# Attention groups in a decoder layer: one operand transfer for four heads, and key blocks added on GpSimd before the sums

**Profile.** One profiled execution on the slowest core, in us unless ns is written; L12 is line 12 of the kernel. 1 busy time (PEld: TensorE's weight loads), 2 busy tenths in 40 slices (PEclk: granted clock), 3 DMA queues, 4 the chain that ended last, 5 costly groups with the idle time before them and its releaser, 6 DMA issues. The chain is left out here.

```text
span 1245.1 us, 15061 instructions
## 1 busy us (share of the span) xinstructions
PE 1019.1 (82%) x4370; PEld 548.1 (44%) x4371; DVE 457.6 (37%) x869; ACT 313.4 (25%) x596; POOL 263.9 (21%) x303
## 2 busy tenths in 40 slices
PE   4688868889697896976794499956988899999994
PEld 2244434445343453533353388843433344444441
DVE  3444235454464544533355433326465200000000
ACT  1122213222132221222231333312411132332321
POOL 2501112111121111211122200015025222222222
PEclk9787889889897899988897699987999999999997
DMA  7511231122311222123312333423337545554542
GB/s 263 152 36 45 77 93 54 23 63 63 80 59 55 63 63 78 48 68 97 97 63 97 99 130 118 160 68 105 135 150 272 186 83 92 94 90 90 92 87 34
DMA packets 55805, 118.97 MB, mean 96 GB/s; under 512 B 11216, under 2 KB 11216, under 8 KB 53968
## 3 DMA queue, kind: packets, MB, share of 16 engines
q1 hardware_dynamic: 33456, 64.11, 17.9%
q0 software_dynamic: 11216, 29.76, 11.1%
q10 hardware_dynamic: 11088, 24.52, 5.6%
HBM read 47.18 MB, written 50.07 MB: 78 GB/s over the span
## 5 line engine op out<-in xcount | busy, mean ns | idle before, releaser
L448 DVE TENSOR_REDUCE negmax<-maxima 128x1 f32<-128x384 f32 (+3 forms) x176 | 110.0, 640 | 234.6 <-PE maxima L755 233.8
L596 ACT ACTIVATE PT<-scoresT 128x512 f32<-128x512 f32 (+1 forms) x176 | 98.4, 559 | 383.8 <-PE scoresT L779 380.6
L777 PE MATMUL scoresT<-QT,KT 97*128 97x128 f32 (+3 forms) x512 | 182.8, 468 | 9.0 <-DMA QT<-negs 9.0
L753 PE MATMUL maxima<-KT,QT 96*128 96x128 f32 (+3 forms) x256 | 92.4, 433 | 100.8 <-issue 63.6
L1187 PE MATMUL c_H<-w,c_xT 128*128 x312 | 143.7, 603 | 2.8 <-issue 1.5
L753 PEld LDWEIGHTS maxima<-KT,QT 96*128 96x128 f32 x256 | 50.5, 227 | 156.6 <-issue 97.2
L777 PEld LDWEIGHTS scoresT<-QT,KT 97*128 97x128 f32 x512 | 87.0, 202 | 73.3 <-issue 48.1
L1242 DVE TENSOR_TENSOR c_a<-c_H,c_sil 128x256 f32<-128x256 f32 x51 | 21.6, 423 | 226.8 <-ACT c_sil L1223 226.8
L1187 PE MATMUL c_Y<-w,c_aT 128*128 (+1 forms) x204 | 96.2, 594 | 1.7 <-ACT c_aT L1229 0.9
L1187 PEld LDWEIGHTS c_H<-w,c_xT 128*128 128x128 f32 x312 | 56.1, 189 | 66.2 <-issue 66.0
L273 POOL TENSOR_TENSOR rEO<-rot 128x512 f32<-128x512 f32 x16 | 20.3, 1269 | 304.7 <-DVE rot L432 304.7
(11 more groups left out here) (224 smaller groups left out, 1503.4 us busy)
## 6 DMA issues: line engine op xcount, KB each, us to landing
xn<-xs_c SPq DMA_DIRECT2D x39, 288.0 KB, 3.5
xs_c<-pad ACTq DMA_DIRECT2D x36, 288.0 KB, 3.3
QT<-rEO SPq DMA_DIRECT2D x128, 64.0 KB, 2.6
w<-in_w SPq DMA_DIRECT2D x8, 1024.0 KB, 5.3
xn<-xs_b SPq DMA_DIRECT2D x19, 256.0 KB, 2.6
ys_b<-xn ACTq DMA_DIRECT2D x19, 256.0 KB, 2.0
xs_b<-pad ACTq DMA_DIRECT2D x18, 256.0 KB, 3.6
w<-in_w SPq DMA_DIRECT2D x9, 512.0 KB, 3.6
```

The source lines that it names most:

```text
L448: v.tensor_reduce(out=negmax[:, block_, heads[0]:heads[0] + n], in_=MX[i % 2][:, 0:n * w].rearrange("p (h k) -> p h k", h=n), axis=AX.X, o ...
L596: a.activation(PT[j][:, heads[0]:heads[-1] + 1, :], ST[i % 2][:, 0:len(heads) * w].rearrange("p (h q) -> p h q", q=w), ACT.Exp).then_inc(s ...
L753: te.matmul(ps[:, x * w:(x + 1) * w], QT[0:QK, slot, block_ * P:w].bitcast(F32R), KT[0:QK, slot, 0:w].bitcast(F32R), start=(x == 0), stop= ...
L777: te.matmul(ps[:, x * w:(x + 1) * w], KT[0:QROW + 1, slot, j * P:(j + 1) * P], QT[0:QROW + 1, slot, j * P:], start=(x == 0), stop=False)
```

**Starting point.**

| what | value |
|---|---|
| time, median of 3 runs | 1254.67 us (1248.72 to 1258.32) |
| the profiled execution | 1247.43 us, span 1245.1 us |
| busy in the span: PE, DVE, ACT, POOL | 1019.1, 457.6, 313.4, 263.9 us |
| maxima products (L753), all 256 | 92.4 us busy, 100.8 us of idle time ahead of them |
| granted TensorE clock, 300 to 330 us | 1.00 |
| granted clock, 335 to 340, 340 to 345, 345 to 350 us | 0.50, 0.50, 0.92 |
| PE busy, 330 to 335, 335 to 340 us | 0.00, 0.00 us |
| two 512-column score products (L777), at 300.86 and at 343.24 us | 1.02 and 1.92 us |

**Task.**

```python
q = x @ Wqa @ Wqb                                  # (4, 512, 16 heads, 96)
q_nope, q_pe = q[..., :32], q[..., 32:]
ckv = x @ Wkva
kv = (ckv[..., :128] @ Wkvb).reshape(b, n, 16, 64) # k_nope, v: 32 each
k_pe = rope(ckv[..., 128:])                        # 64, shared by the heads
qf = concatenate([q_nope, rope(q_pe)])
kf = concatenate([k_nope, k_pe])
scores = where(causal, einsum('bnhd,bmhd->bhnm', qf, kf) * scale, min)
out = einsum('bhnm,bmhd->bnhd', softmax(scores), v)
x = x + out.reshape(b, n, 512) @ Wo
```

**Modification.** Weights are laid out with the four heads innermost, so that one transfer moves a projection of all four heads into their slots: four transfers in a group instead of sixteen, and one instead of four for the maxima. All score tiles of a step now come ahead of the value products, and maxima tiles one place later. GpSimd adds the probabilities of key blocks 1 to 3 to those of block 0 in a tile `later`; one product with ones then gives the sums of queries 128 to 511, and a small one those of the first 128 queries, from block 0 alone (`later` begins as the sum of blocks 0 and 1). The reciprocal is taken in four parts between the maxima, and the output product of step n is that of group n - 1.

```diff
+            def spread(dst, src, k):
+                first = (k % 2) * GROUP
+                sp.dma_start(dst[:, first:first + GROUP, :], src).then_inc(s_qk[k % 2], 16)
...
             def operands(k):
                 sp.wait_ge(s_rope, 2 * k + 2)
-                for h in range(GROUP):
-                    slot, rows = (k % 2) * GROUP + h, slice(h * NOPE, (h + 1) * NOPE)
-                    sp.dma_start(QT[0:32, slot, :], rEO[rows, 0, :]).then_inc(s_qk[k % 2], 16)
-                    sp.dma_start(QT[32:64, slot, :], rEO[rows, 1, :]).then_inc(s_qk[k % 2], 16)
+                spread(QT[0:HALF, :, :], rEO[:, 0, :], k)
+                spread(QT[HALF:ROPE, :, :], rEO[:, 1, :], k)
                 sp.wait_ge(s_ts, pj.count["K", k])
-                for h in range(GROUP):
...
+                spread(QT[ROPE:QK, :, :], nst[:, :], k)
+                spread(KT[ROPE:QK, :, :], kst[:, :], k)
...
+            def add_keys(n, j):
+                pool.wait_ge(s_ex, NF * n + FILLED[j])
+                to = later[:, :, (j - 1) * P:]
...
+                before = PT[0][:, :, P:] if j == 1 else to
+                g.tensor_tensor(out=to, in0=before, in1=PT[j][:, :, :], op=ALU.add).then_inc(s_la, 1)
...
+                add_keys(n, 1)
                 if n > 0:
                     divide(n - 1)
+                add_keys(n, 2)
                 if n > 0:
                     split(n - 1)
+                add_keys(n, 3)
...
+INVERT_AT = (2, 4, 6, 8)
...
+                for f in range(NF):
+                    if m < GROUPS:
                         neg_max(m, f)
...
+                    if f in INVERT_AT and n > 0:
+                        invert(n - 1, INVERT_AT.index(f))
...
-            def sums(n, j):
-                for h in range(GROUP):
-                    last = te.matmul(SUM[h * VD:(h + 1) * VD, j * P:], ones32[:, :], PT[j][:, h, :],
-                                     start=(j == 0), stop=(j == TB - 1))
...
+            def first_sums(n):
+                for h in range(GROUP):
+                    last = te.matmul(SUM[h * VD:(h + 1) * VD, 0:P], ones32[:, :], PT[0][:, h, 0:P], start=True, stop=True)
...
+            def later_sums(n):
+                pe.wait_ge(s_la, 3 * n + 3)
+                for h in range(GROUP):
+                    last = te.matmul(SUM[h * VD:(h + 1) * VD, P:], ones32[:, :], later[:, h, :], start=True, stop=True)
...
                 scores(n, 7)
                 if follow:
+                    maxima(m, 6)
+                scores(n, 8)
+                if follow:
+                    maxima(m, 7)
+                scores(n, 9)
+                if follow:
                     maxima(m, 8)
-                    maxima(m, 9)
+                scores(n, 10)
                 values(n, 0)
                 if follow:
+                    maxima(m, 9)
+                first_sums(n)
+                if follow:
                     maxima(m, 10)
-                sums(n, 0)
...
+                values(n, 1)
                 if follow:
                     shifts(m)
...
-                k, m, w = n + 2, n + 1, n - 2
+                k, m, w = n + 2, n + 1, n - 1
```

More of the change, by code:

```diff
@@ L91, in step @@
             names += [("Wo", w, t) for t in range(TB)]
-        if n == GROUPS - 1:
-            names += [("Wo", n - 1, t) for t in range(TB)]
         if g == 0 and b + 1 < BATCH:
@@ L154, in attention_block @@
         kpt = sb("kpt", [ROPE, 2, SEQ])
-        kps = sb("kps", [ROPE, SEQ])
+        kps = kpt[:, 0, :]
         QT = sb("QT", [P, 2 * GROUP, SEQ])
@@ L163, in attention_block @@
         rinv = sb("rinv", [P, SEQ])
-        OT_high = sb("OT_high", [P, 2, SEQ], F32R)
-        OT_low = sb("OT_low", [P, 2, SEQ], F32R)
+        OT_high = sb("OT_high", [P, SEQ], F32R)
+        OT_low = sb("OT_low", [P, SEQ], F32R)
+        later = sb("later", [P, GROUP, SEQ - P])
         sort = Sorter(carve(rinv), keep, "sb", EX_B, NT, NB_B)
@@ L192, in attention_block @@
         s_st, s_ex = sem("scores_filled"), sem("probs_ready")
-        s_pv, s_oc = sem("values_and_sums_added"), sem("group_out_copied")
+        s_pv, s_sm, s_oc = sem("values_added"), sem("sums_added"), sem("group_out_copied")
+        s_la = sem("later_keys_added")
         s_ri = sem("sums_inverted")
@@ L198, in attention_block @@
         block = ctx.enter_context(nc.Block())
-        QK_DONE = 16 * 4 * GROUP
-        NEG_DONE = 16 * GROUP
+        QK_DONE = 16 * 4
+        NEG_DONE = 16
         @block.sync
@@ L213, in _ @@
                 sp.dma_start(x1[:, b * TB:(b + 1) * TB, :], xv[:, b * TB:(b + 1) * TB, :]).then_inc(s_x[b], 16)
+            def spread(dst, src, k):
+                first = (k % 2) * GROUP
+                sp.dma_start(dst[:, first:first + GROUP, :], src).then_inc(s_qk[k % 2], 16)
             def operands(k):
                 sp.wait_ge(s_rope, 2 * k + 2)
-                for h in range(GROUP):
-                    slot, rows = (k % 2) * GROUP + h, slice(h * NOPE, (h + 1) * NOPE)
-                    sp.dma_start(QT[0:32, slot, :], rEO[rows, 0, :]).then_inc(s_qk[k % 2], 16)
-                    sp.dma_start(QT[32:64, slot, :], rEO[rows, 1, :]).then_inc(s_qk[k % 2], 16)
+                spread(QT[0:HALF, :, :], rEO[:, 0, :], k)
+                spread(QT[HALF:ROPE, :, :], rEO[:, 1, :], k)
                 sp.wait_ge(s_ts, pj.count["K", k])
-                for h in range(GROUP):
-                    slot, rows = (k % 2) * GROUP + h, slice(h * NOPE, (h + 1) * NOPE)
-                    sp.dma_start(QT[ROPE:QK, slot, :], nst[rows, :]).then_inc(s_qk[k % 2], 16)
-                    sp.dma_start(KT[ROPE:QK, slot, :], kst[rows, :]).then_inc(s_qk[k % 2], 16)
+                spread(QT[ROPE:QK, :, :], nst[:, :], k)
+                spread(KT[ROPE:QK, :, :], kst[:, :], k)
                 if k % NG < 2:
@@ L230, in operands @@
                     sp.dma_start(KT[0:ROPE, first:first + GROUP, :],
-                                 kps[:, :].unsqueeze(1).to_broadcast([ROPE, GROUP, SEQ])).then_inc(s_kp[k % 2], 16)
+                                 kps.unsqueeze(1).to_broadcast([ROPE, GROUP, SEQ])).then_inc(s_kp[k % 2], 16)
             def maxima(m):
                 sp.wait_ge(s_ts, pj.count["NEG", m])
-                for h in range(GROUP):
-                    sp.dma_start(QT[QROW:QROW + 1, (m % 2) * GROUP + h, :], negs[h:h + 1, :]).then_inc(s_nr, 16)
+                first = (m % 2) * GROUP
+                sp.dma_start(QT[QROW:QROW + 1, first:first + GROUP, :], negs[:, :].unsqueeze(1)).then_inc(s_nr, 16)
             operands(0)
@@ L277, in kpe_sum @@
                 pool.wait_ge(s_tv, pj.count["kpe", b])
[L278 to L281, removed]
+                g.tensor_tensor(out=kps, in0=kps, in1=kpt[:, 1, :], op=ALU.add).then_inc(s_kpe, 1)
+            def add_keys(n, j):
+                pool.wait_ge(s_ex, NF * n + FILLED[j])
+                to = later[:, :, (j - 1) * P:]
+                if j == 1:
+                    pool.wait_ge(s_sm, 2 * n)
+                else:
+                    pool.wait_ge(s_la, 3 * n + j - 1)
+                before = PT[0][:, :, P:] if j == 1 else to
+                g.tensor_tensor(out=to, in0=before, in1=PT[j][:, :, :], op=ALU.add).then_inc(s_la, 1)
             def divide(n):
-                pool.wait_ge(s_ri, n + 1)
+                pool.wait_ge(s_ri, TB * n + TB)
                 pool.wait_ge(s_oc, 2 * n + 2)
@@ L289, in split @@
                 pool.wait_ge(s_og, n + 1)
-                if n >= 2:
-                    pool.wait_ge(s_pj, pj.index["Wo", n - 2, TB - 1] + 1)
-                g.tensor_copy(OT_high[:, n % 2, :], osb[:, :]).then_inc(s_oh, 1)
+                if n >= 1:
+                    pool.wait_ge(s_pj, pj.index["Wo", n - 1, TB - 1] + 1)
+                g.tensor_copy(OT_high[:, :], osb[:, :]).then_inc(s_oh, 1)
                 pool.wait_ge(s_oh, n + 1)
-                g.tensor_tensor(out=OT_low[:, n % 2, :], in0=osb[:, :], in1=OT_high[:, n % 2, :].bitcast(F32),
+                g.tensor_tensor(out=OT_low[:, :], in0=osb[:, :], in1=OT_high[:, :].bitcast(F32),
                                 op=ALU.subtract).then_inc(s_ol, 1)
@@ L333, in _ @@
                     rope_sums(n + 2)
+                add_keys(n, 1)
                 if n > 0:
                     divide(n - 1)
+                add_keys(n, 2)
                 if n > 0:
                     split(n - 1)
+                add_keys(n, 3)
                 if gi == 2 and b + 1 < BATCH:
                     kpe_sum(b + 1)
+                if gi == 1 and b > 0:
+                    inverse_root(b - 1, mv2, var2, rstd2, s_mv2, s_p2, s_rs2)
                 if gi == 2 and b > 0:
-                    inverse_root(b - 1, mv2, var2, rstd2, s_mv2, s_p2, s_rs2)
-                if gi == 3 and b > 0:
                     scatter(b - 1)
@@ L350, in divide_part @@
                 pool.wait_ge(s_oc, 2 * last + 1)
-                pool.wait_ge(s_ri, last + t + 1)
+                pool.wait_ge(s_ri, TB * last + t + 1)
```

(107 more changed lines are left out.)

**Estimate beforehand.** TensorE was taken to set the attention stage's pace, idling once per group for operands. From 1254.7 us: minus 82 (waits), 34 (clock), 26 (sums), 8 (start), plus 28 (split wait), giving 1133 us, range 1100 to 1172.

**Effect.** New time over old: 0.9464, so faster.

The changed kernel takes 1186.05 us (median of 4 runs, 1184.74 to 1191.49) against 1255.19 us before: the ratio is 0.9464, 95% interval 0.9416 to 0.9511, 69 us less. The forecast was 1133 us, 1100 to 1172: the right direction, but 53 us too far.

What follows compares the result with a forecast made beforehand.

Steps and rivals of the forecast that it cites:

- What bounds the stage: Attention stage: TensorE sets the pace and once per group stands still for operands, 90 us of waits in all.
- When the operands land: Before the first maxima product: about 11 us of TensorE work covers operands needing 8 to 10 us; 82 us back.
- 8 us more at the start: At the start, where two groups' operands are issued in a row: about 8 us expected back.
- The sums: Products giving the sums on TensorE: some 1.25 us a group instead of 2.9, 26 us saved.
- The new wait for the split: Output products: GpSimd additions, 2.5 us of them between division and split, make TensorE wait about 2 us a group, 28 us.
- The clock: After each operand gap TensorE runs near half clock for about 5.5 us; about 34 us over fourteen gaps come back.
- slower rival: All GpSimd additions, about 10 us a group, fall on the path and the clock stays low: about 1265 us; slower, chance 0.03.

**Why the prediction was wrong.**

The main cause of the gain is the merge of the transfers: with sixteen operand transfers to a group, SyncE issued them at some 0.63 us each, one behind another, and TensorE, out of other work, stood still until the operands had landed. In the steps looked at, from the issue of the maxima's transfer to the first maxima product it is now 14.1 us (293.97 to 308.05), where it was 18.5 (321.73 to 340.20). With the sixteen (and the four of the maxima) put back into the changed kernel it took 1245.87 us instead of 1186.05; with the merge alone in the old kernel, 1216.99 us instead of 1257.77. The new order, GpSimd's additions and the smaller sums, without the merge, were worth 12 us. The main cause of the gap to the forecast is TensorE's clock: 34 us were expected back from it, and the loss grew by 3.6 us.

- **What bounds the stage: right. When the operands land: this step failed in part.** TensorE's waits for operands fell from 108.9 to 34.4 us, 74.5 us; forecast were 82 us, and 8 us more at the start. What is left stands mostly in the steps that also move the rotated keys. There the forecast gave TensorE about 11 us of work between the transposed maxima and the first maxima product, and the operands 8 to 10 us. In the step looked at, the trace has 8.3 us (293.3 to 301.6) and, from the first issue at 294.72 to the product at 308.05, 13.3 us. The issue stood behind the maxima's own transfer: issued 8 us earlier, as soon as the last score tile was made, with the rotated keys last, the same transfers cost no wait of the maxima at all, and the kernel took 1140.73 us.
- **The sums: right in kind, too large as a term.** The products with ones went from 46.5 us busy to 13.6 + 6.8 us, 26 us less, as forecast. But they overlap the products beside them, and over all of TensorE the busy time counted at full speed (busy time less what the lower clock adds to it) fell by 18.0 us. With the sums of all key blocks back on TensorE it rose by 16.8 us, and the kernel took 11.5 us more.
- **The new wait for the split: right in place and size.** 28 us were forecast, 30.6 us measured; GpSimd's second addition stands between the division of a group's output and its split into the two parts that the output product needs.
- **The clock: this step failed.** The forecast took back "about 34 us over fourteen gaps", and priced the new waits in its sum by their length alone; a clock that stays low after them stood only in its slower rival, of 1265 us. The loss to the clock (TensorE's busy time times the share of full speed that was not granted) did not fall; it went from 35.0 to 38.6 us. By half-microsecond stretches of the trace, ten of the eleven waits of 2.3 to 2.6 us for the split between 100 and 590 us are followed by the lower level, 1.2 GHz of 2.4: eight for some 3.5 us of work, or about 1.7 us lost, and two for 6 us, or 3.1 us lost. Added up over the 8 us behind each wait, these eleven account for 19.5 of the 38.6 us, and the waits for operands that were left for 16.6. The six old gaps of 10.0 to 11.3 us lost 2.6 us each on average: waits a quarter as long mostly cost two thirds as much. That the waits were the cause is shown by taking them away: with the operands issued earlier the loss was 17.3 us, and with the split ahead of the additions as well 8.0 us, at 1122.62 us. What one wait costs is not fixed: with the operands issued earlier, the same eleven waits for the split were followed by the lower level only six times, and why those six is open.

The Trainium skill, TensorE: Matmul & The Clock Gate, section "HAM oscillation — how this bites in real kernels", says that a loop which waits in every iteration pays the fall of the clock in each of them. The trace agrees for ten of the eleven waits for the split. With the operands issued earlier it holds for six of eleven, and the measurement decides.

By the profiles, up to the first product behind the attention stage, 57.8 us went: 44.9 us of idle time and 18.0 us of work at full speed less, 5.1 us more lost to the clock. The stages behind took 3.8 us less. So the profiles are 61.6 us apart, where the forecast's terms come to 122: the clock was 38 us short (34 expected back, 3.6 given), the waits for operands 15.5, the sums 8, the split 2.6, together 64. The other way went two things that no term stands for, a wait for the last group's split that is 5.4 us shorter and the 3.8 us behind the stage. Some 5 us of small waits and of clock outside the loop make up the rest.

The two kinds of wait were also not independent. With the split moved ahead of the additions, its wait fell from 30.6 to 2.5 us, the one for operands rose from 30.9 to 48.5 us, and only 5 us were won; the operands, issued behind the maxima, arrive no earlier because another wait is gone. After the operands had been issued earlier, the same edit won 18 us (1140.73 to 1122.62).

**What to carry to other kernels.**

Price a wait of TensorE by its length and by the slower work that follows it in the trace, and count a clock gain only as far as the waits go: here many short new ones kept the old loss. Price dropped products by the busy time of the whole engine, not by that of their group, which can overlap others. Where two waits stand in one loop, take away first the one whose transfer starts late: removing the other only shows it. Issue a transfer when its buffer comes free, and not behind one whose source is ready later.

**What the runs showed of the hardware.**

The merged transfers are short to issue but slow to move. The changed kernel's DMA view, 334 to 346 us in slices of 0.3 us:

```profile
DMA  8999999999999899899879999941000000000000
GB/s 116 137 150 123 143 130 130 164 123 130 157 143 116 123 164 137 116 184 143 116 171 246 212 191 184 178 89 21 20 27 0 0 0 0 0 0 0 0 0 0
```

With the DMA engines busy throughout, the operands (128 partitions into 32, four slots each) run at 116 to 184 GB/s; the rotated keys behind them (64 partitions into 64) reach 171 to 246. The Trainium skill, SBUF — State Buffer, section "Door 1: The DMA port swizzle", gives 189 GB/s for 32 partitions and 196 for 64, at 1 MiB. Here, with transfers of 256 and 512 KB, 32 were clearly slower than 64, and the measurement decides. Whether the few target partitions or the spreading of the heads is the reason was not tried.
